# Building the first graph operator without transposes, with another order of loads and wider sums, in a graph-convolution kernel

**Profile.** One profiled execution on the slowest core, in us unless ns is written; L12 is line 12 of the kernel. 1 busy time (PEld: TensorE's weight loads), 2 busy tenths in 40 slices (PEclk: granted clock), 3 DMA queues, 4 the chain that ended last, 5 costly groups with the idle time before them and its releaser, 6 DMA issues.

```text
span 229.6 us, 3955 instructions; the slowest of 8 cores (227.7 to 229.6 us)
## 1 busy us (share of the span) xinstructions
PE 219.1 (95%) x1075; PEld 183.8 (80%) x1075; DVE 176.6 (77%) x409; ACT 112.8 (49%) x188; POOL 23.9 (10%) x41
## 2 busy tenths in 40 slices
PE   7999999999999999999999999999999999999960
PEld 7788888878877888888888888888888888888940
DVE  5569999896688799968667599948667588856971
ACT  3358989522232996703135796613135797302240
POOL 1000000001022220001012230001012130010220
PEclk9999999999999999999999999999999999999995
DMA  7999415000000009203200013000000012000023
GB/s 150 246 296 237 130 46 186 1 0 0 3 0 1 0 21 286 108 0 110 77 0 0 3 56 130 0 3 0 0 1 0 4 69 114 1 3 1 0 91 91
DMA packets 6501, 14.15 MB, mean 62 GB/s; under 512 B 592, under 2 KB 1104, under 8 KB 6096
## 3 DMA queue, kind: packets, MB, share of 16 engines
q1 hardware_dynamic: 5632, 12.60, 18.0%
q10 hardware_dynamic: 848, 1.31, 2.1%
HBM read 9.71 MB, written 4.19 MB: 61 GB/s over the span
## 4 chain that ended last, share of the span: by engine, by line
PE 74%; DVE 10%; issue 7%; ACT 4%; POOL 1%; DVEq 0%; POOLq 0%; ACTq 0%
PE p_main L353 9%; PE p_main L358 9%; PE p_main L354 9%; PE p_main L497 7%; PE p_main L499 7%; PE p_main L498 7%; PE p_at L345 7%; PE p_main L392 3%; PE p_stat L497 2%; PE p_stat L498 2%; PE p_stat L499 2%; PE p_agg L303 2%; PE p_agg L447 1%; PE p_agg L450 1%; PE p_agg L448 1%
## 5 line engine op out<-in xcount | busy, mean ns | idle before, releaser
L353 PE MATMUL p_main<-ath,w1h 128*128 128x512 f32 x120 | 47.0, 392 | 0.0
L358 PE MATMUL p_main<-atl,w1h 128*128 128x512 f32 x120 | 46.7, 389 | 0.0
L354 PE MATMUL p_main<-ath,w1l 128*128 128x512 f32 x120 | 46.7, 389 | 0.0
L497 PE MATMUL p_main<-w2h,rh 128*128 128x512 f32 x96 | 38.1, 397 | 0.0
L499 PE MATMUL p_main<-w2h,rl 128*128 128x512 f32 x96 | 37.5, 390 | 0.0
L498 PE MATMUL p_main<-w2l,rh 128*128 128x512 f32 x96 | 37.4, 390 | 0.0
L688 ACT ACTIVATE yh<-centred,small 128x512 fp32r<-128x512 f32 x15 | 10.9, 723 | 53.1 <-DVE centred L944 43.3
L1041 DVE TENSOR_TENSOR rl<-rr,rh 128x512 fp32r<-128x512 f32 x32 | 22.1, 689 | 8.2 <-ACT rr L605 8.2
L600 ACT ACTIVATE rh<-p_main,vectors_sb 128x512 fp32r<-128x512 f32 x32 | 21.8, 680 | 9.7 <-PE p_main L358 8.9
L358 PEld LDWEIGHTS p_main<-atl,w1h 128*128 128x128 f32 x120 | 22.5, 188 | 4.7
L354 PEld LDWEIGHTS p_main<-ath,w1l 128*128 128x128 f32 x120 | 22.5, 188 | 4.6
(11 more groups left out here) (163 smaller groups left out, 357.9 us busy)
## 6 DMA issues: line engine op xcount, KB each, us to landing
x_sb<-x SPq DMA_DIRECT2D x3, 1024.0 KB, 6.5
out<-t_sb SPq DMA_DIRECT2D x3, 1024.0 KB, 4.6
x_sb<-x SPq DMA_DIRECT2D x4, 256.0 KB, 7.4
x_sb<-w2t SPq DMA_DIRECT2D x1, 1024.0 KB, 13.0
resid<-w1t SPq DMA_DIRECT2D x2, 512.0 KB, 14.6
t_sb<-w2t SPq DMA_DIRECT2D x1, 1024.0 KB, 9.8
adjt_sb<-adjt SPq DMA_DIRECT2D x3, 256.0 KB, 2.7
out<-t_sb SPq DMA_DIRECT2D x3, 256.0 KB, 3.8
```

Source lines behind the costliest of these rows:

```text
L353: pe.matmul(p_main[ht % MAIN][:], w1h[:, dt, cols], ath[:, dt], start=dt == 0, stop=False)
L354: pe.matmul(p_main[ht % MAIN][:], w1l[:, dt, cols], ath[:, dt], start=False, stop=False)
L358: last = pe.matmul(p_main[ht % MAIN][:], w1h[:, dt, cols], atl[:, dt], start=False, stop=dt == DT - 1)
L497: pe.matmul(acc, rh[:, ht, rows], w2h[:, ht, piece.cols], start=ht == 0, stop=False)
```

**Old kernel.**

- time, median of 3 (lowest, highest): 231.06 us (231.03, 231.94)
- profiled execution: span of the slowest core: 229.6 us (all cores 227.7 to 229.6)
- TensorE busy: 219.1 us, 95%
- VectorE busy: 176.6 us, 77%
- ScalarE busy: 112.8 us, 49%
- GpSimd busy: 23.9 us, 10%
- HBM read, written: 9.71 MB, 4.19 MB

**Reference program.**

```python
# x: [128, 128, 512], adj: [128, 128, 128], W1: [1024, 512], W2: [512, 1024], float32
def hypergraph_conv(x, adj, W, b):
    H = (adj != 0).astype(x.dtype)
    w = adj.reshape(N, -1)[:, :C]                     # first row of adj
    xw = einsum('ncd,hd->nch', x, W)
    Dn = einsum('nce,ne->nc', H, w);  Dn = where(Dn > 0, 1 / Dn, 0)
    Be = H.sum(axis=1);               Be = where(Be > 0, 1 / Be, 0)
    m = Be[:, :, None] * einsum('nce,nch->neh', H, xw)
    return Dn[:, :, None] * einsum('nce,neh->nch', H, m) + b

h = relu(hypergraph_conv(x, adj, W1, b1))
h = layer_norm(h, gamma, beta)                        # over 1024
y = hypergraph_conv(h, adj, W2, b2) + x
return _layernorm(x + y)                              # over 512
```

**Change tried.** For the first batch alone, two products with only two columns per graph (`first_d`: the row weights and the ones) give the denominators and counts ahead of S. Their inverses, spread over 128 columns as the stationary operand against the identity (`first_rows`), give a tile that has drec[j] in column j of every row. ScalarE copies that tile out of PSUM, and VectorE multiplies S by it. S is symmetric, so this is G^T directly; the first batch has no transposes. The x products of the first batch run over two graphs of both `dt` and then over the other two. W1's second quarter is loaded behind x, on the queue of SyncE; its third quarter goes ahead of the first half of W2. The splits of W1 and W2 and the beta sums of the first batch are placed elsewhere. In all batches relu and its square lie side by side, so that one instruction over 1024 elements adds both; the low parts of relu tiles 0 to 5 are formed in pairs; and the block sums are one reduction.

```diff
-        rr = sb("rr", [P, RS, COLS])
-        rq = sb("rq", [P, RS, COLS])
+        rrq = sb("rrq", [P, RS, 2, COLS])
+        rr, rq = rrq[:, :, 0], rrq[:, :, 1]
...
+        PAIRED = (1, 3, 5)
+        SPLIT_LAST = PAIRED + (6, 7)
...
             for half in range(2):
                 load_first(half)
+            load_w1(1)
             sp.dma_start(vectors_sb[:].rearrange("p v t -> p (v t)"), vectors).then_inc(consts_loaded, 16)
+            load_w1(2)
             load_w2(0)
-            load_w1(2)
             load_w1(3)
...
+            def first_operator():
+                for half, graphs in enumerate((range(HALF), range(HALF, GB))):
+                    pe.wait_ge(ones_column_ready, 1)
+                    pe.wait_ge(w_ready, half + 1)
+                    pe.wait_ge(ht_ready, HALF * (half + 1))
+                    for i, g in enumerate(graphs):
+                        last = pe.matmul(first_d[half][:, i], ht_sb[:, g], beht_w[:, g, P:], start=True, stop=True)
+                    last.then_inc(first_d_done, 1)
+                    keep_warm(2 - 2 * half)
+                pe.wait_ge(ident_ready, 1)
+                for half, graphs in enumerate((range(HALF), range(HALF, GB))):
+                    pe.wait_ge(d_steps, (4, 8)[half])
+                    for i, g in enumerate(graphs):
+                        last = pe.matmul(first_rows[half][:, i], drec[:, g:g + 1].to_broadcast([P, P]), ident[:],
+                                         start=True, stop=True)
+                    last.then_inc(first_rows_done, 1)
+                    for i, g in enumerate(graphs):
+                        pe.wait_ge((beht_graph_ready, beht_first_ready, beht_last_ready, beht_last_ready)[g], 1)
+                        last = pe.matmul(s_and_d[half][:, i, :P], ht_sb[:, g], beht_w[:, g, :P], start=True, stop=True)
+                    last.then_inc(s_done, 1)
...
             def first_hidden():
-                aggregate_x(0, 0)
-                aggregate_x(0, 1)
+                for half, graphs in enumerate((range(HALF), range(HALF, GB))):
+                    pe.wait_ge(gt_ready, half + 1)
+                    for dt in range(2):
+                        pe.wait_ge(x_first_loaded[dt], 16)
+                        for g in graphs:
+                            last = pe.matmul(p_at[dt][:, g * P:(g + 1) * P], x_ring[0][:, dt, g], gt[:, g],
+                                             start=True, stop=True)
+                        if half == 1:
+                            last.then_inc(at_done, 1)
...
-            keep_warm(10)
-            operator(0)
-            keep_warm(5)
-            pe.wait_ge(ident_ready, 1)
-            transpose_operator(0)
-            keep_warm(0)
+            keep_warm(11)
+            first_operator()
             first_hidden()
...
# ScalarE
+            def copy_first_rows():
+                for half in range(2):
+                    act.wait_ge(first_rows_done, half + 1)
+                    act.activation(g_sb[:, halves[half]], first_rows[half], ACT.Copy).then_inc(first_rows_copied, 1)
...
-            act.dma_start(w1_stage[1].rearrange("p (s t) h -> p s t h", s=2), w1t[1].rearrange("s p t h -> p s t h"))\
-               .then_inc(w1_loaded[1], 16)
...
-            scale_edges(0)
-            copy_gt(0)
+            scale_first_edges()
+            copy_first_rows()
...
             split_w1(1)
             split_at(0, 3)
+            split_w1(2)
             act.wait_ge(consts_loaded, 16)
-            split_w2(0)
-            split_w2(1)
-            split_w2_after = {2: (2,), 3: (3,), 4: (4,), 5: (5,), 6: (6, 7)}
+            split_w2_after = {0: (0,), 1: (1,), 2: (2,), 3: (3,), 4: (4,), 5: (5,), 6: (6, 7)}
...
-                        if ht < 2:
-                            split_w1(ht + 2)
+                        if ht == 0:
+                            split_w1(3)
...
# VectorE
+                denominators(0)
+                inverted(1)
+                denominators_inverted(0)
+                denominators_chosen(0)
+                denominators(1)
+                denominators_inverted(1)
                 dve.wait_ge(be_steps, 2)
-                edges_scaled(0).then_inc(beht_graph_ready, 1)
-                inverted(1)
-                edges_scaled(1).then_inc(beht_first_ready, 1)
-                dve.wait_ge(be_steps, 4)
-                edges_scaled(2).then_inc(beht_graph_ready, 1)
+                dve.tensor_scalar(beht_w[:, 0, :P], ht_sb[:, 0], be[:, 0:1], None, ALU.mult).then_inc(beht_graph_ready, 1)
+                denominators_chosen(1)
...
+            def first_columns(half):
+                dve.wait_ge(first_rows_copied, half + 1)
+                dve.wait_ge(s_done, half + 1)
+                dve.tensor_tensor(gt[:, halves[half]], s_and_d[half][:, :, :P], g_sb[:, halves[half]], ALU.mult)\
+                   .then_inc(gt_ready, 1)
...
+            def split_relu(b, ht, tiles):
+                hts = slice(ht - tiles + 1, ht + 1)
+                slots = slice(hts.start % RS, ht % RS + 1)
+                dve.wait_ge(r_ready, HT * b + ht + 1)
+                dve.tensor_tensor(rl[:, hts], rr[:, slots], rh[:, hts].bitcast(F32), ALU.subtract)\
+                   .then_inc(rl_ready, 1)
             def add_tile(b, ht):
+                dve.wait_ge(q_ready, HT * b + ht + 1)
                 if ht == 1:
-                    dve.tensor_tensor(sums[:, 0], rr[:, 0], rr[:, 1], ALU.add).then_inc(sum_steps, 1)
+                    dve.tensor_tensor(sums[:], rrq[:, 0], rrq[:, 1], ALU.add).then_inc(sum_steps, 1)
                 elif ht > 1:
                     dve.wait_ge(sum_steps, SUM_STEPS * b + ht - 1)
-                    dve.tensor_tensor(sums[:, 0], sums[:, 0], rr[:, ht % RS], ALU.add).then_inc(sum_steps, 1)
+                    dve.tensor_tensor(sums[:], sums[:], rrq[:, ht % RS], ALU.add).then_inc(sum_steps, 1)
...
+            split_w1(2)
             dve.wait_ge(consts_loaded, 16)
             add_beta(0)
             add_beta(1)
-            split_w2(0)
-            add_beta(2)
-            split_w2(1)
-            add_beta(3)
...
                     if first:
-                        if ht < 2:
-                            split_w1(ht + 2)
                         for of_w2 in split_w2_after.get(ht, ()):
                             split_w2(of_w2)
-                        if ht == 6:
-                            residual(b, 0)
+                        if ht < 2:
+                            add_beta(2 + ht)
+                        if ht == 0:
+                            split_w1(3)
```

More of the change, by code:

```diff
@@ L130, in adj_resnorm_kernel @@
         gt_halves = prep4[:, :HALF], stat4[:, :HALF]
+        first_d = [acc[:, :2 * HALF].rearrange("p (g c) -> p g c", g=HALF) for acc in (p_main[2], p_at[1])]
+        first_rows = [acc[:, :HALF * P].rearrange("p (g c) -> p g c", g=HALF) for acc in p_main[:2]]
         p_fold = p_prep[:, :2 * GB * BLOCKS]
@@ L172, in adj_resnorm_kernel @@
         s_done, gt_done, at_done = (sem(n) for n in ("s_done", "gt_done", "at_done"))
+        first_d_done, first_rows_done, first_rows_copied = (
+            sem(n) for n in ("first_d_done", "first_rows_done", "first_rows_copied"))
         z_done, y_done, stats_done, agg_done = (
@@ L193, in adj_resnorm_kernel @@
         shift_aggregated = sem("shift_aggregated")
-        gtl_ready, sumsq_steps, rstd1_ready, rstd2_ready, bias2_ready = (
-            sem(n) for n in ("gtl_ready", "sumsq_steps", "rstd1_ready", "rstd2_ready", "bias2_ready"))
+        gtl_ready, rstd1_ready, rstd2_ready, bias2_ready = (
+            sem(n) for n in ("gtl_ready", "rstd1_ready", "rstd2_ready", "bias2_ready"))
         block = ctx.enter_context(nc.Block())
@@ L202, in adj_resnorm_kernel @@
         LATE_ADD, LAST_HALF_AT = 5, 4
+        PAIRED = (1, 3, 5)
+        SPLIT_LAST = PAIRED + (6, 7)
+        SPLITS = len(SPLIT_LAST)
         BE_STEPS, DREC_STEPS, D_STEPS, VAR1_STEPS, SUM_STEPS = 2, 9, 10, 6, HT - 1
@@ L208, in summed, with split @@
             return SUM_STEPS * b + (ht + 1 if ht < 0 else max(ht, 1))
+        def split(b, ht):
+            if ht < 0:
+                return split(b - 1, ht + HT)
+            return SPLITS * b + sum(1 for last in SPLIT_LAST if last < ht) + 1
         def pieces(b):
@@ L303, in keep_warm @@
                     pe.matmul(p_agg[:, :P], ones[:], ones[:], start=True, stop=True)
+            def first_operator():
[18 more added lines that the diff above has]
+                    last.then_inc(s_done, 1)
             def operator(b):
-                if b == 0:
-                    pe.wait_ge(ones_column_ready, 1)
-                pe.wait_ge(w_ready, b + 1 if b == 0 else b + 2)
+                pe.wait_ge(w_ready, b + 2)
                 if b > 1:
@@ L314, in operator @@
                 for half, ready in enumerate((beht_first_ready, beht_last_ready)):
[L315 to L318, removed]
+                    pe.wait_ge(ready, b + 1)
                     for i in range(HALF):
```

(113 more changed lines are left out.)

**Predicted.** TensorE was taken to bound the kernel almost from the first product of x. From 231.06 us, plus 0.7 for the later hidden products, less 0.2 for a shorter block-sum stall, came 231.6 us, range 230.5 to 232.9.

**Effect.** The kernel now needs 1.6% more time.

| | before | after |
|---|---|---|
| time, median (lowest, highest) | 231.38 us (231.03, 231.94), 4 runs | 235.01 us (234.80, 235.45), 4 runs |
| span of the profiled execution, slowest core | 229.6 us | 233.9 us |
| TensorE, VectorE, ScalarE busy | 219.1, 176.6, 112.8 us | 221.3, 173.1, 113.0 us |
| VectorE instructions | 409 | 361 |

The ratio is 1.0157, with a 95% interval of 1.0138 to 1.0177: 3.6 us slower. VectorE has 3.5 us less to do, and that is worth nothing. Three stretches cost time.

The account below looks back on a forecast made before the run.

Parts of the forecast that it names:

- TensorE bounds the kernel and only its start and its stalls can move the end: From 19.3 to 43.0 us TensorE is always busy; only its hidden products' start, the 0.3 us block-sum stall or a new stall matters.
- the hidden products would begin 0.5 to 0.9 us later: First batch's start: hidden products begin at 12.0 to 12.4 instead of 11.54 us; 0.7 us taken as the loss.
- TensorE's queue of 30 short passes: Ahead of the x products: 15 products at 0.128 us a pass fill 3.84 us, so x begins at 9.7, before 9.38.
- the x products' order: First batch's x products: p_at's first bank is complete after 12 passes instead of 8, 0.55 us later.
- the sum: Reckoning of the start: x products at 9.7, or about 9.35 by VectorE and row copy, then 0.55 us for their order.
- the transfers' new order buys nothing: Loads at the start: no gain from their new order, since TensorE waited for no transfer.
- I give back 0.2: First batch's block sums: fewer, wider sums may shrink the 0.3 us stall, against W2 and beta work added to VectorE; 0.2 us gained.
- its strongest way to the slower side: First batch's loop: VectorE idles for the W2 split, ends sums some 2 us late, stalls TensorE: 233.3 us; slower had 0.23.

**Why the prediction was wrong.**

The prediction was 231.6 us with a range to 232.9, and the time is 235.01. The main cause of the loss is that VectorE ends the first batch's block sums (the sums of relu and its square that the norm needs) late: TensorE waits 1.85 us for them instead of 0.3, and behind that wait the granted clock falls on four of eight cores of the profiled execution, which costs those another 1.5 us. The later start of TensorE's hidden products is a smaller part.

- That TensorE bounds the kernel and only its start and its stalls can move the end: right. A lighter VectorE (3.5 us less busy) was worth nothing, and from the first batch's statistics on the cores whose clock held took the same time as before (52.0 and 52.1 us).
- That the hidden products would begin 0.5 to 0.9 us later, by TensorE's queue of 30 short passes and by the x products' order: right, with 0.9 us over all profiled executions of the kernels with the new operator. Its two halves were each off and made up for it: the x products begin 0.5 us later where the sum had 0.3 or nothing, and the first hidden product follows them 0.35 us later, where the sum had 0.55. With the operator alone the time rose by only 0.16%, as the way to the second batch's statistics gives 0.2 us back and the last batch 0.35, which the sum did not have.
- That the transfers' new order buys nothing: right; with it the hidden products began as before (11.7 us, mean of the cores, against 11.6). On one core x came late for the first product in the one profiled execution of the changed kernel, and in no other kernel.
- "I give back 0.2" for a shorter stall on the block sums: this is the step that failed. The stall grew by 1.55 us instead. The step went by the number of instructions, not by the moment at which the last one ends. With the wide sums alone the stall is 1.5 us and the ratio 1.0072. The pair of relu sum and square sum can only be added when the square is there, so one more piece of 512 elements is left to the end (0.6 us), and the dependent wide sums follow one another at 1.33 us; the sums behind the loop take 6.6 us instead of 5.7 and begin 0.3 us later. With only the order of the loads and the places of the W1 and W2 splits, beta sums and first residual changed, the ratio is 1.0079: VectorE idles 1.5 us for the first W2 split and runs late from there. TensorE stands 0.8 us at the block sums, and another 0.8 us before them, as ScalarE waits 1.9 us instead of 0.6 for VectorE's edge degrees of the next batch before it can go on to relu. The prediction named this idling of VectorE as its strongest way to the slower side, with a stall of 2 us and a time of 233.3 us. The stall came out near that, but the wide sums, which the prediction counted as a help, make the greater part of it: without the changed loads and splits it is still 1.35 us.
- What no step had: the price of a stall isn't its length alone. When the changed kernel's TensorE did other work while VectorE ended its sums, that removed no waiting (0.6, 0.6 and 0.2 us came up later instead), but the clock held, and the ratio fell from 1.0157 to 1.0109. With the loads and the splits, beta sums and residual of the changed kernel put back as before, the stall is 1.35 us, no clock falls in the profiled execution, and the ratio is 1.0072.

For one of the cores whose clock fell the parts are 0.9 (start) + 1.9 (way to the first statistics, of which 1.5 the longer wait) + 1.5 (clock) - 0.35 (last batch) = 3.95 us, and 3.6 were measured. The three parts made alone (the operator, the wide sums, the loads with the placement) add up to 1.67%, against 1.57% for the whole.

The saving by wide sums was also small in itself. The Trainium skill ("VectorE: DVE Perf Modes", The TRN2 errata) gives (N+151)/0.96 ns for such an fp32 addition of N elements, and 691 ns for 512; for 1024 the formula makes an estimate of 1224 ns. The traces have 677 to 684 ns and 1222. By the measured durations a pair saves 0.14 us. But narrow sums that take turns start every 0.60 us, and a wide one is followed after 1.13 to 1.14, so the saving is 0.06 us, and with dependent wide sums it is a loss of 0.13.

**What to carry to other kernels.**

Where one engine is full, ask of every merged or moved instruction when the last result that this engine waits for is ready, not how much busy time is saved: merging two streams makes both wait for the later one and may leave more behind the loop. Read start-to-start distances rather than durations, for independent and for dependent neighbours. And price a stall of the matrix engine with what the clock may do behind it: here, a stall of 1.85 us taken apart into three of at most 0.6 us saved 1.1 to 1.4 us, though the waiting stayed the same.

**What the runs showed of the hardware.**

- A single stall of TensorE of 1.8 to 1.9 us, after more than 30 us of nearly gapless work, was followed by half clock on four of eight cores in each of the two kernels that had it (mean granted clock 0.79 between 50 and 58 us), and cost those cores 1.5 to 1.6 us each time. Stalls of 1.3 to 1.5 us in two other kernels let it stand at 1.00 on all cores of their profiled executions. That isn't certain for every execution: with the wide sums alone (stall of 1.5 us) three executions without a trace had cores with a mean granted clock of 0.983 to 0.985 over the whole run, below the 0.987 that is the lowest of the kernel before. Which cores fall isn't explained: cores 1 and 3 of the changed kernel began their x products at the same 53.19 us, and only one of them fell.
- The eight cores' first hidden products lie up to 1.3 us apart within an execution (11.23 to 12.49 us before), more than the 0.9 us by which the first operator moves them. A change of the start is better read from all cores of several profiles than from one.
